# Attended values in one batch of four key tiles per four heads, with six probability slots and the low part of the context made in place

**Profiler page.** One profiled execution on the slowest core, in us unless ns is written; L12 is line 12 of the kernel. 1 busy time (PEld: TensorE's weight loads), 2 busy tenths in 40 slices (PEclk: granted clock), 3 DMA queues, 4 the chain that ended last, 5 costly groups with the idle time before them and its releaser, 6 DMA issues.

```text
span 2552.0 us, 48351 instructions
## 1 busy us (share of the span) xinstructions
PE 2471.7 (97%) x16506; PEld 1831.6 (72%) x16506; DVE 1828.6 (72%) x3827; ACT 2038.6 (80%) x4945; POOL 416.1 (16%) x402
## 2 busy tenths in 40 slices
PE   4999999999999999999999999999999999999797
PEld 3677777777777777777777777777777777776564
DVE  5777777777777777777777777777777777776355
ACT  1788888888888888888888888888888888888233
POOL 3112111111121121121111111211211211110000
PEclk8999999999999999999999999999999999999898
DMA  4444444434434434434444444344344344433600
GB/s 141 124 109 103 110 109 111 111 100 126 106 90 128 110 91 121 113 97 111 113 104 110 108 109 113 100 129 100 95 128 108 94 120 109 101 86 88 227 5 9
DMA packets 180823, 272.00 MB, mean 107 GB/s; under 512 B 61153, under 2 KB 94433, under 8 KB 173153
## 3 DMA queue, kind: packets, MB, share of 16 engines
q1 hardware_dynamic: 177408, 266.03, 39.4%
q10 hardware_dynamic: 3168, 2.88, 0.3%
HBM read 104.84 MB, written 9.06 MB: 45 GB/s over the span
## 4 chain that ended last, share of the span: by engine, by line
issue 77%; POOL 12%; PE 6%; DVE 2%; DMA 1%; ACT 1%; SPq 1%; POOLq 0%; DVEq 0%; ACTq 0%
POOL ctx_lo L544 9%; POOL o_acc L568 3%; PE ps_proj L1248 1%; DMA turned_stats<-stats_t 1%; PE ps_out L1297 1%; PE ps_tile L1248 1%; PE ps_proj L1079 1%; PE ps_tile L1150 0%; PE ps_proj L1217 0%; PE ps_proj L1275 0%; PE ps_tile L1275 0%; ACT ps_tile L613 0%; DVE block_neg_max L822 0%; DMA alpha_cols<-inverse_sums 0%; PE ps_proj L1111 0%
## 5 line engine op out<-in xcount | busy, mean ns | idle before, releaser
L822 DVE TENSOR_REDUCE block_neg_max<-ps_tile 128x1 f32<-128x512 f32 x1568 | 1080.6, 690 | 589.3 <-PE ps_tile L1150 550.6
L604 ACT ACTIVATE probs<-ps_unit 128x512 f32<-128x512 f32 x1568 | 937.0, 599 | 305.5 <-PE ps_unit L1165 237.5
L613 ACT ACTIVATE ps_tile<-ps_tile,block_neg_max 128x512 f32<-128x512 f32 x1568 | 1037.1, 661 | 75.3 <-DVE block_neg_max L822 66.0
L1150 PE MATMUL ps_tile<-k_stack,q_stack 96*128 96x512 f32 x1568 | 669.0, 427 | 18.9 <-DMA q_stack<-q_lo 8.3
L1165 PEld LDWEIGHTS ps_unit<-q_stack,k_stack 98*128 98x128 f32 x3136 | 594.4, 190 | 126.0 <-ACT probs L604 6.6
L1165 PE MATMUL ps_unit<-q_stack,k_stack 98*128 98x256 f32 x3136 | 632.3, 284 | 2.2 <-ACT probs L604 2.2
L1150 PEld LDWEIGHTS ps_tile<-k_stack,q_stack 96*128 96x128 f32 x1568 | 294.7, 188 | 236.7 <-issue 164.2
L1197 PE MATMUL ps_out<-probs,v_sb 128*32 128x256 f32 x6272 | 419.7, 385 | 0.0
L568 POOL TENSOR_TENSOR o_acc<-o_acc,alpha_cols 128x256 f32<-128x256 f32 x196 | 144.4, 757 | 1513.7 <-DMA alpha_cols<-rows 1513.7
L544 POOL TENSOR_TENSOR ctx_lo<-ctx_raw,ctx_hi 128x512 fp32r<-128x512 f32 x196 | 253.6, 1298 | 427.8 <-DVE ctx_hi L686 416.7
L1079 PE MATMUL ps_proj<-ctx_hi,wk_hi 128*128 128x512 f32 x784 | 310.5, 396 | 12.5 <-POOL ctx_lo L544 12.5
(11 more groups left out here) (185 smaller groups left out, 1605.4 us busy)
## 6 DMA issues: line engine op xcount, KB each, us to landing
k_stack<-k_hi SPq DMA_DIRECT2D x784, 128.0 KB, 2.4
ctx_raw<-in_ctx SPq DMA_DIRECT2D x49, 1024.0 KB, 6.8
k_stack<-k_lo SPq DMA_DIRECT2D x392, 128.0 KB, 2.4
alpha_cols<-rows SPq DMA_DIRECT2D x196, 128.0 KB
weight_raw<-in_w_gate_up SPq DMA_DIRECT2D x22, 256.0 KB, 4.7
turned_stats<-stats_t SPq DMA_DIRECT2D x98, 48.0 KB, 1.5
q_stack<-turned_stats SPq DMA_DIRECT2D x196, 8.0 KB, 2.0
integer_weights<-weight_int ACTq DMA_DIRECT2D x22, 128.0 KB, 3.8
```

Of the source, the lines that this page charges most:

```text
L604: nc.scalar.activation(probs[:, (s // 2) % KT, s % 2, :], ps_unit[:, s % 2, :], ACT.Exp).then_inc(unit_exped, 1)
L613: nc.scalar.activation(ps_tile[:, s % 2, :], ps_tile[:, s % 2, :], ACT.Exp, bias=block_neg_max[:, eta, s:s + 1], accum_out=block_sum[:, et ...
L822: nc.vector.tensor_reduce(block_neg_max[:, (r - 1) % 2, s:s + 1], ps_tile[:, s % 2, :], AX.X, ALU.max, negate=True).then_inc(tile_maxed, 1)
L1150: nc.tensor.matmul(ps_tile[:, s % 2, :], q_stack[0:ROWS, head, P * (s % QT):P * (s % QT + 1)], k_stack[back // 2][0:ROWS, head, :], start= ...
```

**Old kernel.**

- median of 3 runs: 2551.44 us (2550.34 to 2555.41)
- the profiled execution's own time: 2553.8 us
- its span: 2552.0 us
- TensorE busy: 2471.7 us, 97%
- ScalarE busy: 2038.6 us, 80%
- VectorE busy: 1828.6 us, 72%
- GpSimd busy: 416.1 us, 16%
- mean granted TensorE clock: 0.989 of full speed
- window 100 to 2300 us: TensorE busy: 2198.64 of 2200 us
- tile maximum on VectorE (L822): 1568 times, 690 ns
- copy of keys, high part (L778), in a window of four halves: 8 times, 681 ns
- copy of the context, high part (L686), same window: 8 times, 477 ns
- products of the attended values (L1197): 6272 instructions, 385 ns, in 392 batches of 16
- context load, 1024 KB: 49 times, 6.8 us from issue to landing

**Task.**

```python
q = (query @ w_q.T).reshape(B, T_q, N_HEADS, HEAD_DIM)       # 256 tokens, 16 heads of 32
k = (kv_source @ w_k.T).reshape(B, T_kv, N_HEADS, HEAD_DIM)  # 25,088 rows
v = (kv_source @ w_v.T).reshape(B, T_kv, N_HEADS, HEAD_DIM)
attn = softmax(einsum('bqhd,bkhd->bhqk', q, k) * HEAD_DIM ** -0.5)
out = einsum('bhqk,bkhd->bqhd', attn, v).reshape(B, T_q, D_MODEL)
return out @ w_o.T
```

**Modification.** The output products of a group (four heads, four key tiles) are issued in one batch: at step 9 for the first group of a half, at step 1 of the next half for the second. Probabilities get six slots instead of four. To find the room, the raw context is loaded into the place of the low part, which is then made in place; the load of a block is issued at the start of an odd half and waits for the value projection of the block two before. The four high-part copies stand behind steps 6, 7, 10 and 11 instead of 1, 3, 7 and 11.

```diff
+SLOTS = 6
...
-        ctx_raw = sb("ctx_raw", [P, C, BK], F32)
         ctx_hi = [sb(f"ctx_hi{i}", [P, C, BK], F32R) for i in range(2)]
+        ctx_at = place[0]
         ctx_lo = [sb(f"ctx_lo{i}", [P, C, BK], F32R) for i in range(2)]
+
+        ctx_raw = [sb(f"ctx_raw{i}", [P, C, BK], F32, at=ctx_at + 4 * C * BK * i) for i in range(2)]
...
-        probs = sb("probs", [P, KT, 2, BK], F32)
+        probs = sb("probs", [P, SLOTS, 2, BK], F32)
...
-                if r % 2 == 0 and in_range(h, 0, HALVES - 4):
+                if r % 2 == 1 and in_range(h, 3, HALVES - 3):
 
                     nxt = 2 * m + r // 2 + 1
-                    sync.wait_ge(ctx_lo_made, C * nxt)
-                    sync.dma_start(ctx_raw[:], ctx[nxt]).then_inc(ctx_landed, 16)
+                    sync.wait_ge(v_projected, KT * (nxt - 1))
+                    sync.dma_start(ctx_raw[nxt % 2][:], ctx[nxt]).then_inc(ctx_landed[nxt % 2], 16)
...
-                nc.gpsimd.tensor_tensor(ctx_lo[parity][:, c, :], ctx_raw[:, c, :],
+                nc.gpsimd.tensor_tensor(ctx_lo[parity][:, c, :], ctx_raw[parity][:, c, :],
                                         ctx_hi[parity][:, c, :].bitcast(F32), ALU.subtract
                                         ).then_inc(ctx_lo_made, 1)
...
-                        need(act, pair_used, pair - 3)
-                        nc.scalar.activation(probs[:, (s // 2) % KT, s % 2, :], ps_unit[:, s % 2, :],
+                        need(act, pair_used, pair - SLOTS + 1)
+                        nc.scalar.activation(probs[:, pair % SLOTS, s % 2, :], ps_unit[:, s % 2, :],
                                              ACT.Exp).then_inc(unit_exped, 1)
...
-                    if r % 2 == 1 and s in (1, 3, 7, 11) and in_range(h, 1, HALVES - 3):
-                        split_high(2 * m + r // 2 + 1, (r // 2 + 1) % 2, (1, 3, 7, 11).index(s))
+                    if r % 2 == 1 and s in (6, 7, 10, 11) and in_range(h, 1, HALVES - 3):
+                        split_high(2 * m + r // 2 + 1, (r // 2 + 1) % 2, (6, 7, 10, 11).index(s))
...
-                    if s % 4 == 3:
-                        for place in (s // 2 - 2, s // 2 - 1):
-                            if in_range(h, 3, LAST) if place >= 0 else in_range(h, 4, LAST + 1):
-                                output(h, r, m, place)
-
-            def output(h, r, m, place):
...
-                pe.wait_ge(unit_exped, 2 * pair + 2)
-                for j in range(HG):
...
+                    if s == 9 and in_range(h, 3, LAST):
+                        output(h - 3, 0)
+                    if s == 1 and in_range(h, 4, LAST):
+                        output(h - 4, 1)
+
+            def output(half_done, a):
+
+                group = 2 * half_done + a
+                chunk = 2 * (half_done % 2) + a
+                need(pe, out_added, group - 1)
+                pe.wait_ge(v_made, KT * (half_done // 2 + 1))
+                pe.wait_ge(unit_exped, 2 * KT * (group + 1))
+                for kt in range(KT):
+                    for j in range(HG):
+                        head = HG * chunk + j
+                        last = nc.tensor.matmul(ps_out[DH * j:DH * (j + 1), chunk % 2, 0:T],
+                                                v_sb[half_done // 2 % 2][:, kt, DH * head:DH * (head + 1)],
+                                                probs[:, (KT * group + kt) % SLOTS, j // 2, T * (j % 2):T * (j % 2 + 1)],
+                                                start=(kt == 0), stop=(kt == KT - 1))
+                    last.then_inc(pair_used, 1)
```

More of the change, by code:

```diff
@@ L184, in perceiver_layer @@
         down_q = over("down_q", [P, C, I], BF16)
-        spot[0] = v_down_at + 4 * C * H * L
-        assert spot[0] >= k_stack_at + 4 * H * BK
+        spot[0] = max(v_down_at + 4 * C * H * L, k_stack_at + 4 * H * BK)
         gate_q = over("gate_q", [P, IT, D], BF16)
@@ L209, in perceiver_layer @@
         wv_landed = sem("wv_landed")
-        ctx_landed = sem("ctx_landed")
+        ctx_landed = [sem(f"ctx_landed{i}") for i in range(2)]
         w_hi_made = sem("w_hi_made")
@@ L394, in _ @@
             sync.dma_start(wk_raw[:], wk).then_inc(wk_landed, 16)
-            sync.dma_start(ctx_raw[:], ctx[0]).then_inc(ctx_landed, 16)
+            sync.dma_start(ctx_raw[0][:], ctx[0]).then_inc(ctx_landed[0], 16)
             sync.dma_start(wq_raw[:], wq).then_inc(wq_landed, 16)
             sync.dma_start(wv_raw[:], wv).then_inc(wv_landed, 16)
+            sync.dma_start(ctx_raw[1][:], ctx[1]).then_inc(ctx_landed[1], 16)
             def spread_row(rows, chunk, landed):
@@ L682, in split_high @@
             def split_high(blk, parity, c):
-                dve.wait_ge(ctx_landed, 16 * (blk + 1))
+                dve.wait_ge(ctx_landed[parity], 16 * (blk // 2 + 1))
                 need(dve, v_projected, KT * (blk - 1))
-                nc.vector.tensor_copy(ctx_hi[parity][:, c, :], ctx_raw[:, c, :]).then_inc(ctx_hi_made, 1)
+                nc.vector.tensor_copy(ctx_hi[parity][:, c, :], ctx_raw[parity][:, c, :]).then_inc(ctx_hi_made, 1)
             def own_all(instructions):
@@ L1203, in _ @@
             halves(pe, half)
-            output(LAST + 1, (LAST + 1) % 4, (LAST + 1) // 4, -1)
+            output(HALVES - 1, 1)
             def turn_weights(first, last):
```

**Effect.** Change in run time: +1.9%.

The kernel became slower: 2600.89 us against 2552.39 us on the same chip, a ratio of 1.019 (95% interval 1.0173 to 1.0208), 49 us more. The forecast was 2488 us, faster.

The account below looks back on a forecast made before the run. TensorE was taken to bound the main loop. Dropping 196 of 392 batches at about 0.35 us each saves likeliest 69 us, less 5 to 10 us given back: 2488 us, range 2462 to 2520.

Parts of the forecast that it names:

- TensorE bounds the main loop: Main loop: TensorE is busy all the time and takes one ordinary product every 0.24 us.
- a turnover between full-width and 128x32 products: TensorE, around each batch: about 0.35 us fixed per batch; 196 of 392 go away, saving 43 to 84 us, likeliest 69.
- the give-back: Main loop: delays through ScalarE and VectorE return about 5 to 10 us of the gain over the 98 halves.
- it can just keep up: ScalarE, back to back: 1.15 us per step against TensorE's 1.17; it can't catch up before the next batch.
- the two context copies at neighbouring steps: VectorE: two context copies now stand behind neighbouring steps; counted within the 5 to 10 us given back.
- The strongest way to slower: Context load held back 3 us: VectorE blocks at step 6, some 48 blocks lose 2 to 3 us; slower's chance 0.05.
- VectorE's lumps: VectorE: 0.69 us for a maximum, 0.68 for a copy of keys delay ScalarE; within the 5 to 10 us.

**Why the prediction was wrong.**

The main cause: TensorE scores tiles of keys into two banks of PSUM (its output memory), and VectorE's maximum (0.69 us) and ScalarE's exponential (0.66 and 0.19 us) give a bank back 2.0 to 2.1 us after the matmul. In the kernel before, the products that project keys and values were dealt to four steps as 4, 4, 3 and 1, and the batch of attended values stood behind the step with one. It was the cover of that short step. The change moved the batches behind steps 9 and 1, so all four short steps of a half stood bare, with 1.88 us between a tile and the next one in its bank. TensorE now stalled there, about 0.58 us per eight steps in the mean, against 0.33 us saved: 114 us lost, 65 us won, 49 us slower. The proof is the place alone: with the small batches as before and all of the new storage, the kernel took 2553.1 us when they stood behind the short steps and 2646.6 us when they stood two steps earlier. With the large batches moved back behind short steps (two of the four) it took 2552.3 us instead of 2600.9, and with the large batches where the change put them but three projection products behind every step, 2540.1 us.

Point by point:

- That TensorE bounds the main loop, and that a turnover between full-width and 128x32 products has a price of its own, was right. It measured 0.33 us (a batch of 16 instructions costs 1.18 us, one of 32 costs 2.03), against 0.35 forecast, 65 us in all against 69. That it came so near is in part luck: 0.35 was picked between 0.22 and 0.43. The Trainium skill (TensorEngine Tiling (Array Packing), Key Properties) says that changing the tiling mode drains TensorE; the trace agrees with a cost of that kind, 0.33 us for each batch that was merged into another.
- The step that failed is the give-back: what the longer stretches without a batch cost through ScalarE and VectorE. The prediction compared rates: ScalarE needs 1.15 us for a step, TensorE 1.17, so "it can just keep up", and 5 to 10 us were allowed. The rates are right, but 1.17 us is a mean of steps of 6, 6, 5 and 3 slots of 0.24 us, and the question was a latency: when a bank comes free, against when it is wanted again. That was 2.08 us against 1.88 at the short step. The dealing of the products (4, 4, 3, 1) stands in the source beside the old place of the batch, and the forecast did not set the two side by side. The term was 5 to 10 us; it measured about 114 us, of which 96 come at every bare short step alike and 18 once per block.
- Those 18 us are a part that the prediction named and made too small: the two context copies at neighbouring steps. The large batches of the changed kernel stand 11.92 us apart, but 12.29 where these copies lie between, because the second copy takes 0.89 us instead of 0.42 and the maxima behind it come late. By themselves the copies cost nothing: with the same copies and the small batches behind the short steps the kernel took 2553.1 us, as before.
- The strongest way to slower was named as the context load coming late, with 2590 us. That lies near the measured 2600.9, by chance: the load played no part. With the load, the slots and the low part in place changed and only the batches left as they were, the kernel took 2553.1 us against 2553.3 before, and in the changed kernel VectorE never sat waiting for the load ahead of its 196 copies.
- VectorE's lumps are the second part of the give-back. With three products behind every step the large batches gave 2540.1 us, faster than before, but 52 us short of the 2488 that the turnovers alone would leave. A bank is then wanted again after 2.35 us, and a maximum that waits behind another job of VectorE uses that up. Of those 52 us, 6 went when the context copies were set apart (2534.0 us): by the distances of the batches about 12 us were won where the second of two copies no longer waited for GpSimd, and about 8 us came back where a moved copy met other work of VectorE. Which of the other jobs makes how much of the rest was not tried and stays open, and so does what a third bank for the score tiles would bring.
- The uneven dealing was no fault. With even steps under the small batches the kernel took 2591.0 us instead of 2553.1. Dealing and batch were one layout, which keeps about 2.58 us or more between uses of a bank.

**What to carry to other kernels.**

Before moving a block of work on the engine that bounds the kernel, list the starts of the instructions that reuse a bank and take the shortest distance in the new order, not the mean; compare it with the round trip through the other engines, read from one tile in the trace. A batch that looks like a nuisance may be what covers a round trip, so move it together with the filler around it. An engine shown as 96% busy can hide such stalls: here they showed in the distance of starts and in a new releaser of the matmul.

**What the runs showed of the hardware.**

- A matmul that had to wait cost more than the wait. At the short step of the changed kernel the bank was free at 1005.66, the matmul started at 1005.80, and its follower came 0.32 us later instead of 0.24, with a duration of 0.48 instead of 0.40. The same longer distance is seen behind each batch (0.33 us).
- A copy from SBUF to SBUF on VectorE took 0.42 us alone and up to 1.14 us when GpSimd had started its subtraction before it; the copy ended 0.3 us behind GpSimd's end, as if it had run only then. With the copies kept apart the longest of 196 took 0.427 us. VectorE's maximum over PSUM, which ran beside the same GpSimd subtraction, kept its 0.68 us. The Trainium skill (SBUF — State Buffer, Who interferes with whom) describes this as an exclusive lock on a port pair that GpSimd shares with VectorE's copies in a two-port mode, taken by whoever issues first; the trace agrees, with 1.14 against 0.42 us.
